# Holding 28 instead of 8 main pairs beside the list building of a graph layer, and spreading the others over the message and fix stages

### Which function is being tuned?

```python
# x (50000, 256); src, dst, edge_type (12500,), sorted by dst; weight (8, 256, 256)
hx = jnp.einsum('ni,rio->rno', x, weight)
msg = hx[edge_type, src]
agg = jax.ops.segment_sum(msg, dst, num_segments=50000)
h = agg * 0.5 ** 0.5 + h_bias + (x @ loop_weight) * 0.5 ** 0.5
y = x + h
out = (y - mean(y)) / sqrt(var(y) + 1e-5)          # over the 256 features
```

### What does the change do?

The slots become: 28 held main pairs and four more, the 53 message pairs with 74 main pairs between them, six main pairs, 84 main pairs that carry 92 fixes together (eight of them two), six empty slots, and seven fixes alone. PE works on a slot's second fix behind the pair's product.

In the startup each step is one flag group, the sort group of two steps before, and two held pairs. The weights are prepared on DVE ahead of everything that follows the nodes; lane masks of groups 8 to 13 are built on GpSimd. ACT moves raw products through the ring `y_out`, SP stores them raw into the output from slot 5 on. In the message stage, every third message pair from the fifth on, SP loads such a block again into `late` (two places, in the memory of `column_of`), DVE and ACT norm it there, and SP stores it.

GpSimd's gathers of fixes: 8 in the last four message pairs, then group n + 2 ahead of the scatters of group n. `EARLY` is 92.

```diff
-HOLD = 8
-PAUSE = 8
-TAIL = 8
+HOLD = 28
+LEAD = 4
+MIXED = 74
+PAUSE = 6
+TAIL = 7
...
+POOL_LANES = 8
...
-    slots = [("m", m, None) for m in range(HOLD + 6)]
-    m = HOLD + 6
-    with_f = fixes - TAIL
-    blocks = (mains - m - PAUSE - with_f) // 2
+    slots = [("m", m, ()) for m in range(HOLD + LEAD)]
+    m = HOLD + LEAD
     done = 0
     for g in range(messages):
-        slots.append(("g", g, None))
-        while done < (g + 1) * blocks // messages:
-            slots += [("m", m, None), ("m", m + 1, None)]
+        slots.append(("g", g, ()))
+        while done < (g + 1) * (MIXED // 2) // messages:
+            slots += [("m", m, ()), ("m", m + 1, ())]
             m += 2
             done += 1
-    while m < mains - with_f:
-        slots.append(("m", m, None))
+    for _ in range(PAUSE):
+        slots.append(("m", m, ()))
         m += 1
-    f = 0
+    f, rest, first = 0, mains - m, m
     while m < mains:
-        slots.append(("m", m, f))
+        until = (m + 1 - first) * (fixes - TAIL) // rest
+        slots.append(("m", m, tuple(range(f, until))))
+        f = until
         m += 1
-        f += 1
+    slots += [("-", None, ())] * STORE_LATE
     while f < fixes:
-        slots.append(("-", None, f))
+        slots.append(("-", None, (f,)))
         f += 1
     return slots
...
-    AHEAD = 12
+    AHEAD = 8
+    late_at = {g_at[4 + 3 * b]: b for b in range(HELD)}
...
-        s = g_at[MPAIRS - ROWS_RING + i // 2] - 8 if i < AHEAD else f_at[4 * (i // 4) - AHEAD + 3] - 4
+        s = g_at[MPAIRS - 4 + i // 2] - 5 if i < AHEAD else g_at[MPAIRS - 1] - 3 if i < AHEAD + 4 else f_at[4 * (i // 4) - 9] - 3
...
-    EARLY = FT - 5
+    EARLY = (FT - TAIL) // 4 * 4
...
+        late = column_of[:, :, :].rearrange("p c j -> p (c j)")[:, 0:4 * BROWS * D // P].bitcast(F32).rearrange("p (b t d) -> p b t d", t=4, d=D)
...
         def startup(step_f, step_s, step_m, late):
 
-            sorts = 0
-            for k in range(GROUPS):
-                step_f(k)
-                while sorts < GROUPS and 2.5 + 4 * sorts < 4.9 * (k - 3):
-                    step_s(sorts)
-                    sorts += 1
-                if 0 <= k - late - 2 < HOLD:
-                    step_m(k - late - 2)
-            for k in range(sorts, GROUPS):
-                step_s(k)
+            for k in range(GROUPS + 4):
+                if k < GROUPS:
+                    step_f(k)
+                if 2 <= k < GROUPS + 2:
+                    step_s(k - 2)
+                for m in range(2 * (k - 1 - late), 2 * (k - late)):
+                    if 0 <= m < HOLD:
+                        step_m(m)
...
-                    sp.wait_ge(held_normed, 2 * b + 2)
+                    sp.wait_ge(raw_moved, 2 * b + 2)
...
+            def load_late(b):
+                if b >= 2:
+                    sp.wait_ge(late_stored[b % 2], 16 * (b // 2))
+                sp.wait_ge(stored[b % BLOCK_RING], 16 * (b // BLOCK_RING + 1))
+                sp.dma_start(late[:, b % 2, :, :], block_rows(out, b)).then_inc(late_loaded[b % 2], 16)
+
+            def store_late(b):
+                sp.wait_ge(held_normed, 2 * b + 2)
+                sp.dma_start(block_rows(out, b), late[:, b % 2, :, :]).then_inc(late_stored[b % 2], 16)
...
+                if s < HOLD + 5 and s >= 5 and s % 2:
+                    store_block((s - 5) // 2)
...
+                if s == HOLD + 2:
+                    sp.wait_ge(flag_grouped, GROUPS)
...
+                if s - 7 in late_at:
+                    store_late(late_at[s - 7])
+                if s + 4 in late_at:
+                    load_late(late_at[s + 4])
...
+            pool.wait_ge(nodes_ready, 2)
+            for k in range(POOL_LANES, GROUPS):
+                for c in range(k * GROUP, (k + 1) * GROUP):
+                    last = nc.gpsimd.tensor_scalar(lane_mask(c), lane_iota[:, :], node_lo[:, c:c + 1], None, ALU.is_equal)
+                last.then_inc(lo_built_pool, 1)
...
-                else:
+                if j >= MPAIRS - 4:
                     if early_fix == 0:
                         pool.wait_ge(fix_lists_ready, 2)
                         pool.wait_ge(flags_ready, 2)
+                        for i in range(2):
+                            pool.wait_ge(late_stored[i], 16 * ((HELD - 1 - i) // 2 + 1))
                     for i in range(early_fix, early_fix + 2):
                         gather_fix(i)
                     early_fix += 2
...
             for n in range(FGROUPS):
+                for i in group_tiles(n + 2):
+                    if i == 4 * (n + 2) and n >= 2:
+                        pool.wait_ge(fix_scattered[(n - 2) % 4], fix_gathers(n - 2))
+                    gather_fix(i)
                 for i in group_tiles(n):
                     pool.wait_ge(f_normed, i + 1)
                     scatter_fix(i)
-                for i in group_tiles(n + 3):
-                    if i == 4 * (n + 3) and n >= 1:
-                        pool.wait_ge(fix_scattered[(n - 1) % 4], fix_gathers(n - 1))
-                    gather_fix(i)
...
+            dve.wait_ge(loop_in, 16)
+            dve.wait_ge(bias_in, 16)
+            link(nc.vector.tensor_scalar(w_main[:, :], w_main[:, :], C, None, ALU.mult))
...
-            for k in range(5):
+            for k in range(2):
                 build_lanes(k)
...
-                if k + 5 < GROUPS:
-                    build_lanes(k + 5)
-                if k == 1:
-                    prepare_weights()
+                if k + 2 < POOL_LANES:
+                    build_lanes(k + 2)
...
-            def take_held_stats(m):
-                dve.wait_ge(raw_moved, m + 1)
-                for t in range(2):
-                    last = nc.vector.bn_stats(stats[:, ln_slot(m // 2), 2 * (m % 2) + t, :], y_tile(m, t))
+            def take_held_stats(b, half):
+                if half == 0:
+                    dve.wait_ge(late_loaded[b % 2], 16 * (b // 2 + 1))
+                for t in range(2 * half, 2 * half + 2):
+                    last = nc.vector.bn_stats(stats[:, ln_slot(b), t, :], late[:, b % 2, t, :])
                 last.then_inc(held_stats, 1)
...
+                if s in late_at:
+                    take_held_stats(late_at[s], 0)
+                if s - 1 in late_at:
+                    take_held_stats(late_at[s - 1], 1)
+                    aggregate_held(late_at[s - 1])
...
+                b = m // 2
                 act.wait_ge(product, m + 1)
-                nc.scalar.activation(y_out[:, m // 2, 2 * (m % 2):2 * (m % 2) + 2, :], y_ps[bank[m]][:, :].rearrange("p (t d) -> p t d", t=2), ACT.Copy).then_inc(raw_moved, 1)
+                if m % 2 == 0:
+                    wait(act, stored[b % BLOCK_RING], 16 * (b // BLOCK_RING))
+                nc.scalar.activation(y_out[:, b % BLOCK_RING, 2 * (m % 2):2 * (m % 2) + 2, :], y_ps[bank[m]][:, :].rearrange("p (t d) -> p t d", t=2), ACT.Copy).then_inc(raw_moved, 1)
...
-                if f is not None:
+                for f in fs:
                     carry(f)
...
-                for late in (3, 4):
-                    if s - late in group_end:
-                        for i in list(group_tiles(group_end[s - late]))[2 * (late - 3):2 * (late - 2)]:
+                for after in (3, 4):
+                    if s - after in late_at:
+                        norm_held(late_at[s - after], after - 3)
+                    if s - after in group_end:
+                        for i in list(group_tiles(group_end[s - after]))[2 * (after - 3):2 * (after - 2)]:
                             fix_norm(i)
...
-                pe.wait_ge(lo_built, k + 1)
+                if k < POOL_LANES:
+                    pe.wait_ge(lo_built, k + 1)
+                else:
+                    pe.wait_ge(lo_built_pool, k - POOL_LANES + 1)
...
-                if f is not None:
-                    fix(f)
+                if fs:
+                    fix(fs[0])
...
                 if kind != "-":
                     multiply(s, offsets)
+                for f in fs[1:]:
+                    fix(f)
```

120 lines of the change are left out of this document (56 added, 64 removed).

### What does the profiler show before the change?

The page is one execution under the profiler, slowest core; times in us unless marked ns, Lnnn a source line. Parts: engine busy times, 40 slices in busy tenths (PEclk is TensorE's granted clock), DMA queues, the critical chain, the costliest instruction groups (busy, mean ns, idle before and its releaser), DMA issues. The chain is left out here.

```text
span 777.2 us, 15732 instructions
## 1 busy us (share of the span) xinstructions
PE 650.5 (84%) x4550; PEld 566.4 (73%) x4550; DVE 569.1 (73%) x1903; ACT 476.6 (61%) x1143; POOL 422.2 (54%) x426
## 2 busy tenths in 40 slices
PE   1388646588999999999999999999999999999630
PEld 1166326478999999899999999878787878878410
DVE  7949989646566656565665689988989889889730
ACT  2668902455665565556556667787787777777730
POOL 1000008167777777777776700766766666767363
PEclk9999767999999999999999999999999999999955
DMA  5301006566777777776776689899989999998621
GB/s 160 124 28 55 0 16 194 188 211 195 263 251 249 221 250 258 236 252 224 239 252 227 214 267 268 279 308 323 317 298 306 345 318 317 336 304 280 221 81 46
DMA packets 78900, 173.41 MB, mean 223 GB/s; under 512 B 25744, under 2 KB 41426, under 8 KB 78817
## 3 DMA queue, kind: packets, MB, share of 16 engines
q1 hardware_dynamic: 59233, 125.16, 48.0%
q0 software_dynamic: 19584, 47.23, 18.8%
HBM read 100.47 MB, written 78.20 MB: 230 GB/s over the span
## 5 line engine op out<-in xcount | busy, mean ns | idle before, releaser
L750 DVE TENSOR_TENSOR xt_low<-xt_ps,xt_high 128x512 fp32r<-128x512 f32 x241 | 165.1, 685 | 130.0 <-ACT xt_high L962 129.7
L1140 PE MATMUL y_ps<-w_high,xt_high 128*128 128x256 f32 x752 | 213.5, 284 | 0.0
L1140 PE MATMUL y_ps<-w_high,xt_low 128*128 128x256 f32 x752 | 213.1, 283 | 0.0
L1140 PE MATMUL y_ps<-w_low,xt_high 128*128 128x256 f32 x752 | 213.0, 283 | 0.0
L529 POOL DMA_INDIRECT gathered<-in_x,src_at x105 | 113.1, 1077 | 144.0 <-DVE edge_at L734 112.3
L962 ACT ACTIVATE xt_high<-xt_ps 128x512 fp32r<-128x512 f32 x241 | 142.2, 590 | 63.8 <-PE xt_ps L1108 63.6
L997 ACT ACTIVATE y_out<-y_ps,rstd 128x256 f32<-128x256 f32 x376 | 156.7, 471 | 14.1 <-DMA out_rows<-y_out 13.5
L558 POOL DMA_INDIRECT out_rows<-y_fix,fix_at x99 | 98.7, 996 | 95.8 <-ACT y_fix L1036 73.2
L1140 PEld LDWEIGHTS y_ps<-w_high,xt_low 128*128 128x128 f32 x752 | 143.8, 191 | 8.4
L1108 PE MATMUL xt_ps<-ident,x_in 128*128 128x128 f32 (+1 forms) x784 | 120.0, 277 | 34.9 <-DMA x_in<-in_x 15.5
L1140 PEld LDWEIGHTS y_ps<-w_low,xt_high 128*128 128x128 f32 x752 | 144.2, 192 | 0.2
(11 more groups left out here) (164 smaller groups left out, 914.9 us busy)
## 6 DMA issues: line engine op xcount, KB each, us to landing
x_in<-in_x SPq DMA_DIRECT2D x97, 512.0 KB, 5.0
out_rows<-y_out SPq DMA_DIRECT2D x97, 512.0 KB
message_in<-message_rows SPq DMA_DIRECT2D x99, 128.0 KB
keys<-padded_dst SPq DMA_DIRECT2D x13, 508.0 KB, 7.0
w_rel<-in_L_gnn_weight SPq DMA_DIRECT2D x1, 2048.0 KB, 14.3
gathered<-in_x,src_at POOLq DMA_INDIRECT x105, 4.0
message_rows<-message_out,edge_at POOLq DMA_INDIRECT x105
y_fix<-out_rows,fix_at POOLq DMA_INDIRECT x99
```

What stands on the lines that cost most here:

```text
L750: nc.vector.tensor_tensor(xt_low[:, q % XT_RING, :], xt_ps[q % 2][:, :], xt_high[:, q % XT_RING, :].bitcast(F32), ALU.subtract).then_inc(l ...
L1140: return nc.tensor.matmul(to, xt[:, at_row:at_row + P], w, start=start, stop=stop)
```

### How long did it take before?

| | |
|---|---|
| median of three runs | 777.81 us (777.53 to 779.74) |
| the profiled execution | 779.01 us; its span 777.2 us |
| PE, DVE, ACT, POOL busy | 650.5 (84%), 569.1 (73%), 476.6 (61%), 422.2 (54%) us |
| moved by DMA | 173.41 MB, mean 223 GB/s |
| issue to landing, x block of 512 KB; gathered tile; bias | 5.0; 4.0; 4.6 us |

### Faster or slower?

The edit saved 2.6% of the run time.

The changed kernel takes 757.39 us (median of four runs, 756.54 to 761.53), the kernel before 778.58 (four runs beside them, 777.53 to 779.74). The ratio is 0.9738, with a 95% interval of 0.9699 to 0.9777: faster by 21 us where 36 were forecast. The profiled execution took 756.54 us with a span of 754.8, which is 22.4 less than the 777.2 of before and 13.8 more than the forecast of 741. What follows compares spans, and says so where it is a median.

What follows compares the result with a forecast made beforehand. PE and GpSimd were taken as equally full in the message stage, DVE as setting the fix stage. Slot 28 at 136, first fix at 434, last main pair at 690, plus 51 gave span 741, median 742; range 724 to 764.

Steps and rivals of the forecast that it cites:

- The band of 8 us around 742: Whole kernel: the forecast's likeliest outcome, a time within 8 us of 742, chance 0.43.
- Startup: Pairs 0 to 27: PE's steps of 6.98 us set the pace, and slot 28 begins at 136.
- I take nothing: Startup: GpSimd's 42 lane masks, some 13 to 25 us there, were taken to add nothing to the startup.
- Message stage: Slot 28 to the first fix: first fix at 434, 298 us for a stretch that took 341.
- PE alone would need: Message stage: PE's pairs need 260 us from slot 32, done at 406, but PE is held back by GpSimd's scatters.
- covered: Message stage: the 14 late blocks' work on DVE (155 of 253 busy) and ACT (148) adds no time.
- Rival (c): Message stage: GpSimd's pace sets it and an indirect DMA costs 1.4 instead of 1.33: +14, 756, chance 0.1.
- Fix stage: 84 main pairs with 92 fixes: 260 us, 3.09 a slot, the last main pair starting at 690.
- the factor of 0.866: Fix stage: DVE's summed durations of 3.38 us take 2.93 elapsed, as neighbours overlap.
- a doubled slot: Fix stage: each of eight slots with two fixes was charged 0.65 us extra, 5 us in all.
- Rival (a): Fix stage: gathering two groups ahead instead of three makes a ring of latencies: 16 us longer, 758, chance 0.12.
- The end: Last main pair to span's end: 11 us to the last store, 22 DMAs in 29, then 11: 51 us.

Runs made afterwards that it cites:

- e3: The changed kernel with all 14 groups of lane masks built on DVE, none on GpSimd: 755.3 us.
- e9: The kernel before, with PE reading a message pair's two weight offsets into registers one slot earlier: 770.8 us, ratio 0.9884.
- e2: The changed kernel, with PE reading a message pair's two weight offsets into registers one slot earlier, order of pairs the same: 749.1 us.
- e5: The changed kernel without its late blocks, so the rows of the first 14 blocks stay raw in the output: 751.6 us (one run).
- f3: The changed kernel with weight offsets read one slot early and 66 instead of 74 main pairs between messages, so no doubled slots: 750.3 us.
- e6: The changed kernel with GpSimd gathering rows for fixes three groups ahead instead of two, as in the kernel before: 757.6 us.
- e7: The changed kernel with the gathers of the last two groups put behind scatters that stood after them in GpSimd's queue: 758.1 us.
- e4: The changed kernel with 8 instead of 28 held pairs, the 20 others standing between the messages (94 instead of 74): 759.4 us.
- f1: The changed kernel with DVE preparing the main weights behind the second sort group, as in the kernel before: 766.4 us.

### Why was the prediction right, and where it was not?

It forecast faster, 742 in 724 to 764; 757.4 came. The direction and the range hold. The band of 8 us around 742, which had the greatest chance, does not, and 757.4 lies in the range for a reason that none of the rivals names.

**Startup, +3.** The step came out as worked: 87 of 89 us busy, a step of 6.9 us (turns at 41.69 and 48.60 two pairs apart). The miss is at the third step, which DVE releases at 37.9 instead of 35.8: the bias landed 0.6 later, and "I take nothing" for GpSimd's masks should have been 1.4 us (e3). That step then took 8.5 us instead of 7.0 at the lower clock, where the forecast had full speed from there, and the others give back 0.7. Together this is 2.9 of the 3.1. The masks took 44.6 us of GpSimd instead of 13 to 25; at the 0.6 us that one takes alone they would have taken 25. So the price was some 20 us on GpSimd and 1.4 on DVE: most of it falls on GpSimd, as argued, but not all. The Trainium skill (GPSIMD Engine Reference, Key points) says that the two contend where DVE reads two SBUF inputs or is in a 2-port mode. The trace agrees: 3.50 us for a mask beside DVE's two-input products, 0.60 beside its reduction.

**Message stage, +10: the step that failed** is "PE alone would need 53 x 1.97 + 74 x 2.10 = 260 us from slot 32 and be there at 406; it is held back". Both kinds of pair were priced by their products, and the register load between neighbouring messages was left out: 17.4 us. PE took from 149.6 to 433.6 for these slots, 284.0 us: 260, the 17.4, another 3.1 of waits for `xt_high` and `xt_low`, and 3.5 that no row names. In the trace of before 13.3 us of such gaps stood under "issue"; the prediction calls GpSimd just as full as PE there and has no term for them. e9 shows that 8 us of them were on the path. Undone one at a time, the late load is worth 8.4 (e2) and the late blocks, called "covered", 4.9 (e5). Their sum is 3 more than the miss; whether they add was not tried. That GpSimd's last scatter would be at 424 was right for a kernel in which GpSimd sets the pace: e2 has it at 425.8 and a span of 742.6 (the profiled one is its fastest run, the median is 749.1).

**Rival (c)** gave 756, nearly what came, by the wrong mechanism, so that its number fits is luck. A transfer cost 1.33 us, not 1.4, and GpSimd waited for PE, not PE for GpSimd.

**Fix stage, -0.6.** 255.4 us for 83 slots is 3.08 a slot, against 3.09. It holds by two errors against each other, which is luck: the factor of 0.866 was too dear for single slots (2.90 us where it gives 2.93, and 2.85 in f3), and a doubled slot too cheap (5.04 us where it gives 4.78). Rival (a) was refuted as stated (e6).

**The end, +1.4.** The gathers that wait for the last store start 12.9 us after the last main slot's fix, where 11 was taken; the 22 transfers from there are as worked. e7 shows that the queue is not the only bound: the latency of the last group is as long.

**What the title of the change gets credit for.** Not its 20 pairs. They bring 2 us (e4), the weights' place 9 (f1). What is left of the 21, some 10, is left to the raw rows that free the ring and to the new dealing of slots; neither was tried by itself, so this is not shown. The ring shows in the first scatter: it comes 17 to 18 us after the first slot (139.1 to 156.2, and 114.4 to 132.1 in e4), and 35 in the kernel before (123.1 to 158.3), of which two more slots ahead of the first message are some 4. Only with the gaps gone are the held pairs worth more: 749.1 against 759.4, 10 us, taking for each number of held pairs the better place of the load.

The best kernel run is e2, 0.9615 [0.9595, 0.9634] of the kernel before and about 8 us under the changed one.

### What carries over to other kernels?

A pair priced by its busy rows can have a second price that shows only as idle "issue" ahead of it: before a change alters which kinds of work are neighbours, count those idles per neighbour and scale them. Idle time of PE is slack only if another engine is shown to wait for nothing at the end of the stage; two engines that look equally full do not settle which one leads. And when work is moved into a half-empty stretch, price what it does to both stretches: here 24.7 us in one bought 42 in the other, less 12 of new gaps.

### What did the runs show of the hardware?

- Loading two registers on PE ahead of matmuls that use them left PE idle for up to 1.7 us: 1.2 us mean ahead of the second of two such pairs (15.9 us in 13, changed kernel), one gap of 0.4 us in 37 behind two pairs with fixed addresses, and in part moved rather than removed by loading one pair earlier (6.1 us in 15 in e2).
- A lane mask of 128x128 in f16 takes GpSimd 0.6 us at first (4.92 / 8) and 1.2 us on average beside DVE's weights, lists and sort groups (38.35 / 32), up to 3.5 beside a product with two inputs; DVE's early chain of 21 us grows by 1.3.
- An indirect DMA costs GpSimd the same 1.33 us at 301 GB/s as at 237 (1.01 and 1.04 busy, 0.30 between).
- A startup with nothing edited in it moves by up to 3.7 us between executions: 1.4 by where one small load (the bias) lands, and 1.5 to 2.8 by a drop of PE's granted clock to 1.2 GHz that lasts 3.4 or 6.8 us and is missing in one run (125.2 to 126.5 us from the weights to slot 28 with it, 123.7 without).
